# Gated graph layers: composed weights, and the sum over edges taken of transposed h

### What is the reference?

```python
A = (adj != 0).astype(x.dtype)
h = x
for l in range(5):
    m = jnp.einsum('bnd,de->bne', h, weight[l])
    agg = jnp.einsum('bij,bid->bjd', A, m)
    gi = agg @ w_ih.T + b_ih          # three gates: r, z, n
    gh = h @ w_hh.T + b_hh
    r = sigmoid(i_r + h_r)
    z = sigmoid(i_z + h_z)
    n = tanh(i_n + r * h_n)
    h = (1.0 - z) * n + z * h
x = layernorm(x + h * mask[..., None])
```

### What does the change do?

The message weight of each layer and the input weight of each gate are multiplied on the chip at the start: the five message weights are transposed, copied, multiplied with the three gate weights and copied to `w_agg`. The sum over edges is then taken of h itself, with nodes on the partitions, and `w_agg` of the layer is used in place of `w_ih`. In the first layer (u < 2) h is x, which is loaded once more with nodes on the partitions (`x_first`, two loads of 256 KB for each pair). In the other layers TensorE transposes h, and ScalarE copies the result to `h_rows` in the place in its order where it copied m. All message weights are now loaded by ScalarE's queue, ahead of the biases and the identity.

```diff
         @block.sync
                         dram["adj_nm"]...).then_inc(adj_loaded, 16)
+                    sp.dma_start(x_first[:, s, :].rearrange("p (b d) -> p b d", b=TILE),
+                                 dram["x_nm"][:, bass.ds((it * 2 + s) * TILE, TILE), :]).then_inc(first_loaded[s], 16)
                 if it is 0:
-                    sp.dma_start(w_msg[:, 1:LAYERS, :], dram["L0_weight"][:, 1:LAYERS, :]).then_inc(w_msg_in, 16)
                     sp.dma_start(norm_t[:], dram["adj_groups_t"]).then_inc(groups_in, 16)
...
-            sp.dma_start(w_msg[:, 0:1, :], dram["L0_weight"][:, 0:1, :]).then_inc(w_first_in, 16)
         @block.scalar
             act.dma_start(w_ih[:], dram["L0_w_ih"]).then_inc(w_ih_in, 16)
+            act.dma_start(w_msg[:], dram["L0_weight"]).then_inc(w_msg_in, 16)
...
             act.wait_ge(const_ready, 2)
+            act.wait_ge(w_msg_turned, 1)
+            nc.scalar.copy(w_msg_t[:, 0:4].rearrange("p l d -> p (l d)"), ps[:, HN[0], :])
+            nc.scalar.copy(w_msg_t[:, 4], ps[:, Z[0], 0:P]).then_inc(w_msg_t_ready, 1)
+            for layer, bank in enumerate(COMPOSE):
+                act.wait_ge(w_agg_done, layer + 1)
+                nc.scalar.copy(w_agg[:, layer].rearrange("p g d -> p (g d)"), ps[:, bank, 0:3 * P]).then_inc(w_agg_ready, 1)
...
-                    act.wait_ge(m_done, turn + 1)
-                    nc.scalar.copy(m_sb[:, s, :], ps[:, SHARED[s], :]).then_inc(m_copied, 1)
+                    if u > 1:
+                        act.wait_ge(h0_turned, it * (STEPS - 2) + u - 1)
+                        nc.scalar.copy(h_rows[:, s, :], ps[:, SHARED[s], :]).then_inc(h0_copied, 1)
...
         @block.tensor
-            pe.wait_ge(w_first_in, 16)
+            pe.wait_ge(consts["identity_in"], 16)
+            pe.wait_ge(w_msg_in, 16)
+            for layer in range(LAYERS):
+                one = nc.tensor.transpose(ps[:, HN[0], layer * P:(layer + 1) * P] if layer < 4 else ps[:, Z[0], 0:P],
+                                          w_msg[:, layer, :], consts["identity"][:])
+            one.then_inc(w_msg_turned, 1)
+            pe.wait_ge(w_ih_in, 16)
+            pe.wait_ge(w_msg_t_ready, 1)
+            for layer, bank in enumerate(COMPOSE):
+                nc.tensor.matmul(ps[:, bank, 0:3 * P], w_msg_t[:, layer, :], w_ih[:].rearrange("p g d -> p (g d)"),
+                                 start=True, stop=True).then_inc(w_agg_done, 1)
...
-                    for g in range(TILE):
-                        one = nc.tensor.matmul(ps[:, SHARED[s], g * P:(g + 1) * P], state[:, s, g * P:(g + 1) * P],
-                                               w_msg[:, layer, :], start=True, stop=True)
-                    one.then_inc(m_done, 1)
+                    if u > 1:
+                        for g in range(TILE):
+                            one = nc.tensor.transpose(ps[:, SHARED[s], g * P:(g + 1) * P], state[:, s, g * P:(g + 1) * P],
+                                                      consts["identity"][:])
+                        one.then_inc(h0_turned, 1)
...
-                    pe.wait_ge(m_copied, turn + 1)
                     if u < 2:
+                        pe.wait_ge(first_loaded[s], (it + 1) * 16)
                         pe.wait_ge(edges_ready, it * 2 + s + 1)
+                    else:
+                        pe.wait_ge(h0_copied, it * (STEPS - 2) + u - 1)
+                    if it is 0 and u == 0:
+                        pe.wait_ge(w_agg_ready, LAYERS)
+                    rows = x_first if u < 2 else h_rows
                     for g in range(TILE):
-                        one = nc.tensor.matmul(ps[:, SHARED[1 - s], g * P:(g + 1) * P], m_sb[:, s, g * P:(g + 1) * P],
+                        one = nc.tensor.matmul(ps[:, SHARED[1 - s], g * P:(g + 1) * P], rows[:, s, g * P:(g + 1) * P],
                                                edges[:, s, g * P:(g + 1) * P], start=True, stop=True)
...
-                    nc.tensor.matmul(ps[:, R[s], :], w_ih[:, 0, :], agg_sb[:, s, :], start=False, stop=True).then_inc(r_done, 1)
+                    nc.tensor.matmul(ps[:, R[s], :], w_agg[:, layer, 0, :], agg_sb[:, s, :], start=False, stop=True).then_inc(r_done, 1)
...
```

More of the change, by code:

```diff
@@ L76, in gated_convolution @@
         w_msg = sb("w_msg", [P, LAYERS, P])
+        w_msg_t = sb("w_msg_t", [P, LAYERS, P])
+        w_agg = sb("w_agg", [P, LAYERS, 3, P])
+        x_first = sb("x_first", [P, 2, COLS])
         w_ih = sb("w_ih", [P, 3, P])
@@ L86, in gated_convolution @@
         edges = sb("edges", [P, 2, COLS])
-        m_sb = sb("m_sb", [P, 2, COLS])
+        h_rows = sb("h_rows", [P, 2, COLS])
         agg_sb = sb("agg_sb", [P, 2, COLS])
@@ L103, in gated_convolution @@
         R, Z, HN, SHARED = (0, 1), (2, 3), (4, 5), (6, 7)
-        w_first_in, w_hh_in, w_ih_in, w_msg_in = sem("w_first_in"), sem("w_hh_in"), sem("w_ih_in"), sem("w_msg_in")
+        COMPOSE = (SHARED[0], SHARED[1], R[1], Z[1], HN[1])
+        w_hh_in, w_ih_in, w_msg_in = sem("w_hh_in"), sem("w_ih_in"), sem("w_msg_in")
+        w_msg_turned, w_msg_t_ready = sem("w_msg_turned"), sem("w_msg_t_ready")
+        w_agg_done, w_agg_ready = sem("w_agg_done"), sem("w_agg_ready")
+        first_loaded = [sem(f"first_loaded{s}") for s in range(2)]
         small_in = sem("small_in")
@@ L110, in gated_convolution @@
         edges_ready = sem("edges_ready")
-        m_done = sem("m_done")
-        m_copied = sem("m_copied")
+        h0_turned = sem("h0_turned")
+        h0_copied = sem("h0_copied")
         agg_done = sem("agg_done")
@@ L407, in pair @@
                     pe.wait_ge(agg_copied, turn + 1)
[L408 to L411, removed]
-                    nc.tensor.matmul(ps[:, R[s], :], w_ih[:, 0, :], agg_sb[:, s, :], start=False, stop=True).then_inc(r_done, 1)
-                    nc.tensor.matmul(ps[:, SHARED[s], :], w_ih[:, 2, :], agg_sb[:, s, :], start=True,
+                    nc.tensor.matmul(ps[:, R[s], :], w_agg[:, layer, 0, :], agg_sb[:, s, :], start=False, stop=True).then_inc(r_done, 1)
+                    nc.tensor.matmul(ps[:, SHARED[s], :], w_agg[:, layer, 2, :], agg_sb[:, s, :], start=True,
                                      stop=True).then_inc(n_done, 1)
-                    nc.tensor.matmul(ps[:, Z[s], :], w_ih[:, 1, :], agg_sb[:, s, :], start=False, stop=True).then_inc(z_done, 1)
+                    nc.tensor.matmul(ps[:, Z[s], :], w_agg[:, layer, 1, :], agg_sb[:, s, :], start=False, stop=True).then_inc(z_done, 1)
                     if u == 0 and it is not 0:
```

### Where does the old version spend its time?

One profiled execution on the slowest core, in us unless ns is written; L12 is line 12 of the kernel. 1 busy time (PEld: TensorE's weight loads), 2 busy tenths in 40 slices (PEclk: granted clock), 3 DMA queues, 4 the chain that ended last, 5 costly groups with the idle time before them and its releaser, 6 DMA issues. The chain is left out here.

```text
span 1656.0 us, 22721 instructions
## 1 busy us (share of the span) xinstructions
PE 1358.4 (82%) x6231; PEld 1043.3 (63%) x6231; DVE 1006.6 (61%) x2925; ACT 531.5 (32%) x1212; POOL 569.8 (34%) x849
## 2 busy tenths in 40 slices
PE   7599999999999996999365614988798888888885
PEld 4366565665656653999254513976687677668773
DVE  3376667676666762171678854466556746763766
ACT  3244344443444340132144447122112202220221
POOL 1123333332433330010346555144334414532444
PEclk9799999999999995565687755567556755755675
DMA  1100101010010002000100006200200030012001
GB/s 68 64 20 20 38 0 38 0 38 19 19 38 0 0 0 59 18 1 0 62 26 25 0 0 240 79 8 14 84 0 13 7 83 7 7 16 74 7 7 38
DMA packets 23051, 51.08 MB, mean 31 GB/s; under 512 B 4253, under 2 KB 6621, under 8 KB 22373
## 3 DMA queue, kind: packets, MB, share of 16 engines
q1 hardware_dynamic: 20399, 49.50, 10.1%
q10 hardware_dynamic: 2592, 0.97, 0.2%
HBM read 27.29 MB, written 8.85 MB: 22 GB/s over the span
## 5 line engine op out<-in xcount | busy, mean ns | idle before, releaser
L226 POOL TENSOR_TENSOR zh<-z,h 128x512 f32<-128x512 f32 x64 | 96.4, 1506 | 270.5 <-ACT z L197 270.5
L307 DVE SCALAR_TENSOR_TENSOR n_pre<-ps,b_hh,r 128x512 f32<-128x512 f32 x80 | 60.1, 751 | 140.8 <-ACT r L195 140.8
L1288 ACT ACTIVATE r<-ps,bias 128x64 f32<-128x64 f32 x128 | 40.3, 315 | 273.8 <-PE ps L1550 141.1
L317 DVE TENSOR_TENSOR n<-n,z 128x512 f32<-128x512 f32 x80 | 112.5, 1406 | 21.1 <-ACT n L199 21.1
L1337 POOL TENSOR_TENSOR zx<-z,x_par 128x64 f32<-128x64 f32 x128 | 42.0, 328 | 231.4 <-ACT z L1290 230.1
L1531 PE MATMUL ps<-adj,X 128*128 x512 | 107.3, 394 | 15.2 <-DMA X<-h_nm 15.2
L1531 PEld LDWEIGHTS ps<-adj,X 128*128 128x128 f32 x512 | 106.8, 325 | 16.1 <-issue 16.1
L396 PE MATMUL ps<-edges,m_sb 128*128 128x128 f32 x640 | 87.3, 280 | 35.1 <-ACT m_sb L191 19.6
L396 PEld LDWEIGHTS ps<-edges,m_sb 128*128 128x128 f32 x640 | 81.1, 193 | 54.5 <-DVE edges L300 25.6
L195 ACT ACTIVATE r<-ps,b_rz 128x512 f32<-128x512 f32 x80 | 55.0, 687 | 123.6 <-PE ps L412 123.6
L193 ACT COPY agg_sb<-ps 128x512 f32<-128x512 f32 x80 | 46.9, 586 | 134.4 <-PE ps L396 134.4
(11 more groups left out here) (217 smaller groups left out, 3376.7 us busy)
## 6 DMA issues: line engine op xcount, KB each, us to landing
h_in<-in_x_fm SPq DMA_DIRECT2D x16, 256.0 KB, 2.8
adj<-in_adj_nm SPq DMA_DIRECT2D x8, 512.0 KB
X<-in_x_nm SPq DMA_DIRECT2D x8, 512.0 KB, 3.7
x_in<-X SPq DMA_DIRECT2D x16, 256.0 KB, 2.4
staged<-X SPq DMA_DIRECT2D x8, 512.0 KB, 3.0
x_kept_scratch<-X SPq DMA_DIRECT2D x8, 512.0 KB, 3.7
inverse_fm<-inverse_by_node SPq DMA_DIRECT2D x4, 1024.0 KB, 9.7
result<-x_kept_scratch SPq DMA_DIRECT2D x16, 256.0 KB, 3.7
```

Source lines behind the costliest of these rows:

```text
L226: nc.gpsimd.tensor_tensor(zh[:, s, :], z[:, s, :], src[:, s, :], ALU.mult).then_inc(zh_ready, 1)
L307: nc.vector.scalar_tensor_tensor(out=n_pre[:, s, :], in0=ps[:, HN[s], :], scalar=b_hh[:, 2:3], in1=r[:, s, :], op0=ALU.add, op1=ALU.mult). ...
L317: nc.vector.tensor_tensor(n[:, s, :], n[:, s, :], z1[:, s, :], ALU.mult).then_inc(n_scaled, 1)
```

### How fast was the old version?

| | |
|---|---|
| time, median of 3 (lowest, highest) | 1661.3 us (1658.61, 1662.54) |
| span of the profiled execution | 1656.0 us |
| TensorE busy | 1358.4 us (82%) |
| VectorE busy | 1006.6 us (61%) |
| ScalarE busy | 531.5 us (32%) |
| GpSimd busy | 569.8 us (34%) |
| TensorE busy, 100 to 200 us / 200 to 300 us | 96.08 us / 97.97 us |
| TensorE busy, 40 to 100 us | 41.97 us |
| granted TensorE clock, 100 to 600 us / 600 to 700 us | 1.00 / 0.60 |

### What happened to the run time?

The edit cost 0.78% of the run time.

The changed kernel takes 1673.03 us (median of 4, 1672.06 to 1680.17) against 1660.28 us before (median of 4): the ratio is 1.0078, with a 95% interval of 1.006 to 1.0095. The change makes the kernel slower by about 13 us. The profiled execution has a span of 1671.9 us, 15.9 more than that of before.

A forecast was written before the change was run, and what follows sets the result against it. In the gated stage TensorE was taken as nearly always busy, with a second loop through tanh and ScalarE's copy almost as long. 1661.3 us, minus 10 for the turns, plus 4 for later group matrices, gave about 1655 us, range 1647 to 1662.

The forecast's parts named there:

- That point does not move, so nothing is gained: 16 first-layer turns: message product and copy vanish, but the sum over edges still waits for VectorE's edges; gain nothing.
- The transposes' gain: Layers 2 to 5: four transposes (0.60 us) replace four message products (1.05); 0.16 of 0.45 us gained per turn, 10 us.
- the copy behind tanh would take over as the limit: Layers 2 to 5: ScalarE's copy waits for tanh, not the product; ready 0.21 us before the sum, TensorE would wait for it.
- That a later stall swallows the late start: First pair: start some 12 us late, swallowed by VectorE's 18.42 us wait for group matrices, themselves pushed back 3 to 4 us.
- The way to slower that the forecast had named: Loads and composition push the first pair some 17 us past its stall, 7 more than turns save: 1668 us; slower 0.12.

### Why was the prediction wrong?

**The time.** 1655 us were forecast and 1673.03 measured, slower instead of faster. The kernel is slower because TensorE, relieved of the first layer's message products, waits about 2 us instead of 1 for VectorE's edges in each first-layer turn. Behind nine of these 14 waits in pairs 2 to 8 its granted clock falls to 0.50, so that the products there take nearly twice as long (the reset gate's 1.91 us instead of 1.02). The first-layer turns of pairs 2 to 8 lost 13.9 us in this way. With these products put back as work whose result nobody reads, the waits shrank from 28.7 to 15.4 us, the clock stayed at 1.00, and the kernel took 1660.52 us, as before the change. With the first-layer part of the change alone, and no transposes of h in the later layers, it took 1675.1 us.

**"That point does not move, so nothing is gained" is the step that failed.** In the first-layer turns, the forecast said, the sum over edges waits for VectorE's edges and would start no earlier without the message products, so these turns stood in its sum with nothing; they measured a loss of 13.9 us. The first half is right as long as the clock is up: between pairs 3 and 4 it is 6.88 us before and 6.87 after from the reset gate's product to the next turn's sum over edges. The second half took an idle TensorE for a free one. The forecast had looked at what the removed work was worth and not at what it did: it filled part of a wait, and with it the clock stayed up. The profile before showed how much time the work would leave, 15.5 us in 15 waits plus about 0.9 us of products in each. It also showed falls: behind the 18 us stall in the first pair, the sum over edges took 2.07 us instead of 1.05, and at the start the first reset gate's product, right behind a wait of 2.02 us for the identity, took 1.97 us instead of 1.02.

The sizes agree. Nine stretches at 0.50 make 30.7 us; at half speed some 15 us of work at full speed are lost in them by estimate, and 13.9 us were measured. With the first-layer part alone it was seven stretches and 11.3 us. The levels are 2.4 and 1.2 GHz. The Trainium skill ("TensorE: Matmul & The Clock Gate", Part 1) names the same two levels and says that the throttled one is the default, from which activity releases the engine. This trace agrees in the levels, and has 0.50 only behind waits, though not behind all, from 100 to 600 us.

**The transposes' gain was mis-sized.** For transposes in place of message products in layers 2 to 5, 0.16 us a turn, 10 us in all, was forecast, and 0.05 us came. That the copy behind tanh would take over as the limit was right. But the slack was read from the first product of the sum (0.21 us behind the copy) and not from its weight load, which already stood 0.05 us behind the copy, as close as a reader that waits for it. The copied tile is the stationary operand. The load comes 4.60 us behind the reset gate's product in both kernels. In the changed one the first product starts with it and no longer 0.16 us later, but the group takes 1.16 us instead of 1.05, and of the 0.16 us 0.11 are lost again before the next reset gate's product (2.29 us against 2.18). In pairs 2 to 8 all turns away from the first layer gained 1.9 us. The Trainium skill ("TensorE: Matmul & The Clock Gate", "Architectural detail: the array is 16× 32×32, not 1× 128×128") says that TensorE's queue can take a weight load ahead of products in flight. The kernel before agrees: the load at 238.35 us began while products that the trace has from 238.08 to 238.67 were under way.

**That a later stall swallows the late start was right, and it came cheaper than feared.** The forecast had the first pair's long stall, for the loads of the group matrices, swallow the late start, and put 4 us for it into the sum. TensorE came 16.8 us late to its first turn, where 12 were estimated, and the group matrices 0.9 us late, where 3 to 4 were, without a working for either. The stall in the first pair shrank from 18 to 4.5 us and left 1.2 us at the second pair. The way to slower that the forecast had named, a start that outgrows the stall, was not how the time was lost. With the first layer as before and only layers 2 to 5 changed (1664.48 us against 1660.82), the start did outgrow the stall, for 3.5 us at the second pair.

**What stays open.** Behind the gated stage the profiles differ by up to 6 us in lines that nobody touched, where the granted clock is about 0.6; one profile of each kernel cannot say whether the change has a part in it. And the first-layer loss differs from pair to pair (the first-to-second distance is 8.76 us in one and 10.57 in two others), though the waits are nearly alike: the clock fell behind nine of 14, 0.1 to 1.6 us after the work had resumed. Why behind these and not behind the other five, all of 1.81 or 1.82 us, nor behind one of 2.3 us in the first pair, no run shows.

### What carries over to other kernels?

Before work is taken from an engine, look at what ends the wait behind it: if that is another engine, the work was filling the wait, and on TensorE an emptier wait can cost the granted clock for the products behind it, as it did here in nine of 14 turns. A cheaper step gains only the slack up to the next thing that is waited for, and here that slack had to be read at the weight load, not at the first product, because the tile waited for was the stationary operand. A late start can be swallowed by a later, longer stall (here 1.2 of 16.8 us were left), so look for the stall first.

### What did the runs show of the hardware?

- Behind a wait of 1.98 us (to 258.16) the granted clock fell to 0.50 and was back at 1.00 before 264 us; waits of 0.93 to 1.12 us in the same places of the kernel before left it at 1.00. Not every wait of about 2 us was followed by a fall: in the changed kernel five of 14, all of 1.81 or 1.82 us, were not (behind the one to 344.66 the reset gate's product took 1.02 us), and with the first-layer part alone seven of 14 were not.
- Sixty products that nobody reads, an estimated 13 us of TensorE's work (four start 0.9 us ahead of what follows them, in 15 turns), made the changed kernel about 12 us faster, with the granted clock at 1.00 from 100 to 600 us.
- Fewer loads did not make the last one on the other queue land earlier: without the loads of `x_first`, the identity was waited for until 26.69 us, against 19.40 with them and 15.17 in the kernel before. Without them the group matrices were issued 1 us earlier than in the changed kernel, ahead of more of the other queue's loads; whether that is what costs the 7 us was not tried.
